# Causal attention: two units of mixes together, scores head by head with searches between, scores four units ahead

**Trace summary.** One profiled execution on the slowest core, in us unless ns is written; L12 is line 12 of the kernel. 1 busy time (PEld: TensorE's weight loads), 2 busy tenths in 40 slices (PEclk: granted clock), 3 DMA queues, 4 the chain that ended last, 5 costly groups with the idle time before them and its releaser, 6 DMA issues. The chain is left out here.

```text
span 2850.3 us, 29000 instructions
## 1 busy us (share of the span) xinstructions
PE 2514.2 (88%) x10104; PEld 1201.7 (42%) x10104; DVE 1813.5 (64%) x2559; ACT 1895.0 (66%) x1277; POOL 1777.0 (62%) x807
## 2 busy tenths in 40 slices
PE   4789998999998989998988485789999999999997
PEld 2333333334343434343333162345555455555553
DVE  6667676767676767676655374556665655656552
ACT  0699999999999999999999431223433333333343
POOL 0277777777777777777777522245656565655664
PEclk7899999999999999999999676799999999999997
DMA  4212122131221211311200003231222222222200
GB/s 136 59 38 80 36 67 50 40 80 34 51 68 36 72 46 40 80 36 46 57 12 12 8 1 89 56 72 40 56 52 45 63 51 57 51 49 53 49 20 20
DMA packets 87315, 143.02 MB, mean 50 GB/s; under 512 B 15219, under 2 KB 20851, under 8 KB 87171
## 3 DMA queue, kind: packets, MB, share of 16 engines
q1 hardware_dynamic: 87170, 141.17, 20.7%
HBM read 37.68 MB, written 27.28 MB: 23 GB/s over the span
## 5 line engine op out<-in xcount | busy, mean ns | idle before, releaser
L498 POOL TENSOR_TENSOR da_sums<-da_sums,da_weights 128x1024 f32<-128x1024 f32 x448 | 1069.2, 2387 | 171.3 <-ACT da_weights L473 134.4
L578 DVE TENSOR_SCALAR da_weights<-da_scores 128x1024 f32<-128x1024 f32 x512 | 625.3, 1222 | 371.4 <-PE da_scores L419 369.7
L1512 ACT ACTIVATE ca_weights<-ca_scores 128x512 f32<-128x512 f32 (+3 forms) x640 | 309.7, 532 | 621.4 <-PE ca_scores L1470 351.2
L434 PE MATMUL da_mixed<-da_weights,da_values 128*64 128x512 f32 x2048 | 593.6, 662 | 145.2 <-ACT da_weights L473 145.2
L1616 POOL TENSOR_TENSOR ca_sums<-ca_sums,ca_weights 128x1024 f32<-128x1024 f32 (+3 forms) x264 | 520.4, 1971 | 251.1 <-ACT ca_weights L1512 243.5
L418 PE MATMUL da_scores<-da_q_high,da_k_both 128*128 128x512 f32 x1024 | 517.2, 505 | 9.2 <-DMA da_q_low<-da_aux 5.8
L463 ACT ACTIVATE da_weights<-da_weights 128x4096 f32<-128x4096 f32 x128 | 456.4, 3614 | 101.4 <-DVE da_weights L578 101.0
L1667 DVE TENSOR_REDUCE ca_maxima<-ca_found 128x1 f32<-128x512 f32 (+3 forms) x640 | 367.8, 606 | 176.0 <-PE ca_found L1393 101.8
L471 ACT ACTIVATE da_weights<-da_weights,da_eps 128x4096 f32<-128x4096 f32 (+1 forms) x96 | 464.8, 4842 | 0.4
L473 ACT ACTIVATE da_weights<-da_weights 128x4096 f32<-128x4096 f32 (+1 forms) x96 | 457.0, 4760 | 9.1 <-ACT da_weights L471 0.4
L419 PE MATMUL da_scores<-da_q_low,da_k_both 128*128 128x512 f32 x1024 | 417.6, 408 | 0.0
(11 more groups left out here) (165 smaller groups left out, 2490.8 us busy)
## 6 DMA issues: line engine op xcount, KB each, us to landing
k_store<-da_top SPq DMA_DIRECT2D x128, 128.0 KB
da_k_both<-k_store SPq DMA_DIRECT2D x32, 512.0 KB
da_q_high<-da_top SPq DMA_DIRECT2D x128, 128.0 KB
ca_k_both<-ca_top SPq DMA_DIRECT2D x128, 128.0 KB, 2.3
ca_q_high<-ca_top SPq DMA_DIRECT2D x128, 128.0 KB, 2.3
k_store<-da_rest SPq DMA_DIRECT2D x64, 128.0 KB
da_q_low<-da_rest SPq DMA_DIRECT2D x64, 128.0 KB
ca_k_both<-ca_rest SPq DMA_DIRECT2D x64, 128.0 KB, 2.3
```

The source lines that it names most:

```text
L434: last = pe.matmul(mixed[rows, t % 2, :], values[:, p % 2, c, rows], weights[:, u % RING, half * QB:(half + 1) * QB], start=c == 0, stop=c ...
L498: pool.tensor_tensor(total, total, weights[:, u % RING, :], ALU.add).then_inc(summed, 1)
L578: dve.tensor_scalar(weights[:, g % RING, :], scores[:, g % 2, :], -2.0, 0.0, ALU.mult, ALU.max).then_inc(clipped, 1)
L1512: act.activation(weights[:, g % RING, h, c0:QB], scores[:, k % BANKS, c0:QB], ACT.Exp, scale=SCALE).then_inc(weighed, 1)
```

**Old kernel.**

| | before |
|---|---|
| median of 3 runs | 2852.45 us (2850.94 to 2854.27) |
| profiled execution, its time | 2852.25 us |
| its span | 2850.3 us |
| TensorE matmul busy | 2514.2 us (88%) |
| VectorE / ScalarE / GpSimd busy | 1813.5 / 1895.0 / 1777.0 us |
| from 1790 to 2800 us: TensorE / VectorE / ScalarE / GpSimd busy | 969.0 / 585.5 / 383.7 / 572.6 of 1010 us |
| granted TensorE clock there | 0.98 |

**Computes.**

```python
x = x + _L0_attn_ref(_layernorm(x), ...)       # distance attention, 16 heads
x = x + _L0_ffn_ref(_layernorm(x), ...)        # feed-forward with fp4 rounding
x = x + _L1_attn_ref(_layernorm(x), ...)       # causal attention: the stage of the change
x = x + _L1_ffn_ref(_layernorm(x), ...)        # Fourier feed-forward

def _L1_attn_ref(x, wq, bq, wk, bk, wv, bv, wo, bo):   # H = 16 heads of 64
    q = (x @ wq.T + bq).reshape(Bx, Sx, H, DK).transpose(0, 2, 1, 3)
    k = (x @ wk.T + bk).reshape(Bx, Sx, H, DK).transpose(0, 2, 1, 3)
    v = (x @ wv.T + bv).reshape(Bx, Sx, H, DV).transpose(0, 2, 1, 3)
    q, k = _rope(q, k)
    scores = jnp.einsum('bhqd,bhkd->bhqk', q, k)
    scores = jnp.where(causal[None, None], -jnp.inf, scores)
    attn = jax.nn.softmax(scores / math.sqrt(DK), axis=-1)
    out = jnp.einsum('bhqk,bhkd->bhqd', attn, v)
    out = out.transpose(0, 2, 1, 3).reshape(Bx, Sx, H * DV)
    return out @ wo.T + bo
```

**Change tried.** The program now takes units two at a time: both mixes, then side pieces (up to four projections; an `M` as soon as its last search is modelled as done), then the four score heads of the two units that stand four units ahead. A score atom is one head, and before each of them, and after the fourth, up to two searches are placed; before, searches stood after a mix (two) and after a score (three). A search may be placed up to 0.3 us of the model's time before its bank is free. The number of score banks, search banks, side banks and weight buffers, the matmuls and their shapes stay.

```diff
@@ -1056,7 +1056,7 @@
     RING = 8
     BANKS = 2
     SLOTS = 4
-    LAG = 2
+    LAG = 4
     FINDS = 2
     SIDES = 3
     SCALE = float(DH) ** -0.5
@@ -1133,7 +1133,9 @@
     HEAVY = ("KA", "KB", "QA", "QB", "V")
     PE_COST = {"KA": 1.0, "KB": 1.0, "QA": 1.0, "QB": 1.0, "V": 1.2, "M": 0.4, "X": 0.27, "D": 1.0, "O": 1.2}
     DVE_COST = {"KA": 0.8, "KB": 1.5, "QA": 0.8, "QB": 1.5, "V": 0.8, "M": 0.0, "X": 0.7, "D": 0.0, "O": 0.8}
-    SEARCHES = 3
+    TURNS = 4
+    SLACK = 0.3
+    SEARCHES = 2
     EARLY = 12.0
     HELD = {"KB": 4.5, "QB": 4.5, "M": 0.8, "D": 4.5}
     RATE = 1.62
@@ -1167,11 +1169,13 @@
 
     def arranged():
 
+
         rotations, searches, program = deque(), deque(), []
         for piece, due in prepared():
-            (rotations if piece[0] in HEAVY else searches).append((piece, due))
+            if piece[0] != "M":
+                (rotations if piece[0] in HEAVY else searches).append((piece, due))
         now, vector, finds, banks = 0.0, 0.0, deque([0.0] * FINDS), deque([0.0] * SIDES)
-        moved = {}
+        moved, ready, marks = {}, {}, deque()
 
         def put(piece):
             nonlocal now, vector
@@ -1185,50 +1189,62 @@
             if kind == "QB":
                 moved[piece[1]] = until + 3.0
             program.append(("P", piece))
+            if kind == "X" and piece[2] + 1 == len(groups(piece[1])):
+                marks.append(("M", piece[1]))
+                ready[marks[-1]] = until + 0.4
+
+        def look():
+
+            for _ in range(SEARCHES):
+                if not searches or searches[0][1] > main + EARLY or len(marks) > 1:
+                    break
+                if moved.get(searches[0][0][1], 1e9) > now or finds[0] > now + SLACK:
+                    break
+                put(searches.popleft()[0])
 
         def prepare(t):
             while rotations and rotations[0][0][1] <= t:
                 put(rotations.popleft()[0])
             while searches and searches[0][0][1] <= t:
                 put(searches.popleft()[0])
-
+            while marks and marks[0][1] <= t:
+                put(marks.popleft())
+
+        main = 0.0
         prepare(0)
-        program += [("S", g) for g in range(LAG)]
+        program += [("S", k) for k in range(2 * LAG)]
         later = deque()
-        for g in range(TOTAL + 8):
-            for atom in ("A", "S"):
-                h = g if atom == "A" else g + LAG
+        for g in range(0, TOTAL + 8, 2):
+            for h in (g, g + 1):
                 if h < TOTAL:
-                    if atom == "S" and where(h)[3] == 0:
-                        prepare(step_of[h])
-                    program.append((atom, h))
+                    program.append(("A", h))
                     now += 0.1 + (spans[h] - 0.1) / 2
-                    if atom == "A" and h + 1 == first[step_of[h] + 1]:
+                    if h + 1 == first[step_of[h] + 1]:
                         later.append((g + 4, ("D", step_of[h])))
-                main = starts[min(g, TOTAL)]
-                if atom == "A" and searches and searches[0][0][0] == "M" and searches[0][1] <= main:
-                    if finds[-1] + 0.4 <= now and banks[0] <= now:
...
-                        break
-                    put(searches.popleft()[0])
+            main = starts[min(g + 1, TOTAL)]
+            if marks and ready[marks[0]] <= now and banks[0] <= now:
+                put(marks.popleft())
+            if later and later[0][0] <= g and banks[0] <= now:
+                piece = later.popleft()[1]
+                put(piece)
+                if piece[0] == "D":
+                    later.append((g + 4, ("O", piece[1])))
+            for _ in range(TURNS):
+                if not rotations or rotations[0][1] > main or banks[0] > now:
+                    break
+                piece = rotations[0][0]
+                if piece[0][0] == "Q" and piece[1] >= SLOTS and g < first[piece[1] - SLOTS + 1] - LAG:
+                    break
+                put(rotations.popleft()[0])
+            for k in range(2 * (g + LAG), 2 * (g + LAG) + 4):
+                look()
+                if k < 2 * TOTAL:
+                    if k % 2 == 0 and where(k // 2)[3] == 0:
+                        prepare(step_of[k // 2])
+                    program.append(("S", k))
+                    now += 0.05 + (spans[k // 2] - 0.1) / 4
+                if k % 4 == 3:
+                    look()
         while later:
             piece = later.popleft()[1]
             put(piece)
@@ -1248,7 +1264,8 @@
         if atom == "A":
             return False
         if atom == "S":
-            return where(what)[3] == 0 and piece[1] <= step_of[what] and piece[0] in ("KB", "QB", "M")
+            begins = what % 2 == 0 and where(what // 2)[3] == 0
+            return begins and piece[1] <= step_of[what // 2] and piece[0] in ("KB", "QB", "M")
         if next_in_bank(piece) == what or what[0] == "O" and piece == ("D", what[1]):
             return True
         if what[0] in ("KB", "QB") and piece[0] in ("KB", "QB"):
@@ -1449,9 +1466,11 @@
             else:
                 project_out(piece)
 
-        def score(g):
+        def score(k):
+
+            g, h = divmod(k, 2)
             t, p, j, u, c0 = where(g)
-            if u == 0:
+            if u == 0 and h == 0:
                 pe.wait_ge(aux_moved[t % 2], 16 * AUX_MOVES * (t // 2 + 1))
                 for kind in range(2):
                     pe.wait_ge(rest_moved[kind], 16 * REST_MOVES * (t + 1))
@@ -1460,18 +1479,16 @@
                 if j == 0 and p < 2:
                     pe.wait_ge(k_filled, 2 * p + 2)
             keys = slice(u * P, (u + 1) * P)
-            for h in range(2):
-                k = 2 * g + h
-                if k >= BANKS:
...
-                    last = pe.matmul(out[:, c0:c0 + P], identity_b[:, :], masks[:, 0:P], start=False, stop=True)
-                last.then_inc(score_full, 1)
+            if k >= BANKS:
+                pe.wait_ge(weighed, k - BANKS + 1)
+            out = scores[:, k % BANKS, :]
+            pe.matmul(out[:, c0:QB], k_both[:, p % 2, h, 0, keys], q_high[:, t % SLOTS, h, c0:QB],
+                      start=True, stop=False)
+            last = pe.matmul(out[:, c0:QB], k_both[:, p % 2, h, 1, keys], q_low[:, t % SLOTS, h, c0:QB],
+                             start=False, stop=u < 4 * j)
+            if u >= 4 * j:
+                last = pe.matmul(out[:, c0:c0 + P], identity_b[:, :], masks[:, 0:P], start=False, stop=True)
+            last.then_inc(score_full, 1)
 
         def mix(g):
             t, p, j, u, c0 = where(g)
@@ -1501,16 +1518,15 @@
             act.wait_ge(side_full[bank], n + 1)
             return side[:, bank, :], side_free[bank]
 
-        def weigh(g):
+        def weigh(k):
+            g, h = divmod(k, 2)
             c0 = where(g)[4]
-            if g >= RING:
+            if g >= RING and h == 0:
                 act.wait_ge(mixing, g - RING + 1)
                 act.wait_ge(summed, g - RING + 1)
-            for h in range(2):
-                k = 2 * g + h
-                act.wait_ge(score_full, k + 1)
-                act.activation(weights[:, g % RING, h, c0:QB], scores[:, k % BANKS, c0:QB], ACT.Exp,
-                               scale=SCALE).then_inc(weighed, 1)
+            act.wait_ge(score_full, k + 1)
+            act.activation(weights[:, g % RING, h, c0:QB], scores[:, k % BANKS, c0:QB], ACT.Exp,
+                           scale=SCALE).then_inc(weighed, 1)
 
         def round_keys(t):
             bank = bank_of(("KB", t))[0]
@@ -1573,7 +1589,7 @@
             elif atom == "S":
                 weigh(what)
                 scored += 1
-                while open_pieces and open_pieces[0][0] < scored - 1:
+                while open_pieces and open_pieces[0][0] < scored - 2:
                     run_piece(open_pieces.popleft()[1])
             else:
                 open_pieces.append((scored, what))
@@ -1722,7 +1738,7 @@
                 end(open_pieces.popleft()[1])
             if atom == "S":
                 scored += 1
-                while open_pieces and open_pieces[0][0] < scored - 2:
+                while open_pieces and open_pieces[0][0] < scored - 4:
                     end(open_pieces.popleft()[1])
             elif atom == "P":
                 begin(what)
```

**Outcome.** Slower: a run takes 1.1% more time than it did.

The changed kernel takes 2884.92 us (median of four runs, 2879.51 to 2886.7) against 2852.11 us for the kernel before (four runs too): slower by 33 us, ratio 1.0111 with a 95% interval of 1.0093 to 1.0128. That lies above the range of the prediction and on the other side of it.

The account below looks back on a forecast made before the run. TensorE was taken to set the pace in the causal stage: 2852 us, less 50 for saved switching, plus 25 for waits on score banks, gave 2827 us, range 2798 to 2860 (faster 0.72, same 0.10, slower 0.18).

Parts of the forecast that it names:

- The searches, forecast as free: Causal stage: with a search after each score head a pair of units loses nothing; the sum held no search wait.
- the forecast's sentence on how it might go the other way: Causal stage: bunched searches wait for VectorE or leave heads bare in all 160 pairs; 74 us lost against 50, about 2876.
- The wait for score banks, forecast as 25 us: Four score heads through two banks: third needs first's exponential; 0.46 us lost in a third of 160 pairs, 25 us.
- Saved switching, forecast as 50 us: TensorE, causal stage: one 0.31 us trip into the mix and back per two units, 160 trips fewer, 50 us saved.
- The lead of four units, forecast as hardly paying: Causal stage: the longer lead before mixes hardly pays, since mixes seldom wait now; no us in the sum.
- The reason given for the trip: TensorE switches between fp32r scores and searches and fp32 mixes and side pieces; estimated 0.31 us per trip.

**Why the prediction was wrong.**

**The main cause.** The change put the score heads and searches of two units close together, behind two mixes, while scores and searches still have two banks each. TensorE then waits for the exponential that frees a score bank and for VectorE's reduction that frees a search bank. The complete changed kernel lost 33 us (2884.9 against 2852.1). With the exponential and the reduction cut short to 32 columns it took 2798.9 us, and the kernel before, cut in the same way, 2830.0 us: the loss of 33 us turns into a gain of 31. The two waits thus cost the changed kernel some 64 us more than the kernel before. They can't be split exactly, because one takes over when the other goes: the exponential's share is 16 us while the reductions have their full length and 34 us when they are short; that of the searches is 30 and 48 us. From the fifth of the stage's 32 steps on, where the granted clock was 1.00 in all these runs, the shares are 19 and 35 us, and 25 and 41 us.

**The searches, forecast as free: the step that failed.** The sum took the searches for a filler of the gaps between heads and gave their own wait no price. In the program 278 of the 640 searches stand before the first head of a group of four, 166 after the fourth and only 188 between (8 more belong to the very first step). In the trace of the changed kernel two of them meet VectorE still busy with earlier reductions, four in a row of 2.39 us, and hold up the mixes behind them by 0.26 us. The reductions shortened alone took 45 us off the changed kernel and 15 us off the one before, and of these 15 next to nothing from the fifth step on (854.1 us against 854.6). That VectorE was busy for only 118.4 of 200 us in mid-stage before the change said nothing here: its work arrives in bunches. The searches' wait for VectorE stood only in the forecast's sentence on how it might go the other way, which named 2876 us, the figure nearest to the measured one. That nearness is luck: its 74 us were reckoned from heads without searches in all 160 pairs of units, and 83 of the 160 groups are so.

**The wait for score banks, forecast as 25 us: about the right size, from two figures that were both too low.** The step held that without a search between the heads a pair of units loses 0.46 us (0.37 us of waiting and 0.09 us that no row is given for), that a search after each head takes the loss away, and that a third of the 160 pairs is bare, with nothing between its heads. In the trace two units without searches or pieces took 4.52 us; by their rows they would take about 3.91 without the wait, so they lose about 0.61 us. With exponential and reduction cut short they took 4.10 us. The program has 83 groups of four heads with nothing between them out of 160, a half and not a third; 45 of them lie on the diagonal, where heads are shorter; what a pair loses there was not read. Cutting the exponential short gave 16 to 34 us more in the changed kernel than in the one before, and it left a part of the wait. That 25 us lies between these is luck. That the wait is real is also seen with nothing left out: moving the searches from ahead of the first head to between the second and the third in 46 of the 83 groups gained 12 us (2872.6 us).

**Saved switching, forecast as 50 us: it is there, its size is open.** The forecast took a trip of TensorE from score matmuls into a mix and back for 0.31 us, and counted 160 trips fewer. Two mixes in a row took 1.87 us where two single ones took 2 x 1.01, and the rows of a bare pair put the whole trip at about 0.37 us (4.28 - 3.91, an estimate). Of the 50 us, 31 were seen as a net gain with both waits cut short. That net still contains the wait that the short exponential leaves in a bare pair (4.10 us instead of about 3.91) and whatever the lead of four units costs, so the saving itself is likely larger than 31 us; by how much was not run. The reason given for the trip, the change between fp32r and fp32, is not what the rows show on the way out of a mix (last section).

**The lead of four units, forecast as hardly paying: nearly right.** It paid nothing: given that lead alone, the kernel before took 2858.3 us, 6.5 us more, a fifth of the loss. How much of this the changed kernel pays isn't shown; its first mix of the stage came at 1755.4 us, against 1757.6 before and 1762.0 with the lead alone.

**What to carry to other kernels.**

Grouping like work to save switches also groups the demand on whatever it goes through: count the banks and the round trip of one bank (here 0.85 us to the exponential and 0.55 us for it, against 1.03 us for the two heads that cover it, 0.34 + 3 x 0.23) before counting the switches saved. Price each shared buffer in the new order, also that of an engine that is idle 40% of the time on average. To find the worth of two waits that cover for each other, take away each alone and both together, in the kernel before too: here, with either taken away alone the changed kernel was still 17 or 3 us behind, and with both it was 31 us ahead. And look where along the stage a control gains: most of the 15 us that the shorter reductions gave the kernel before fell in the first four steps, where the granted clock differed too.

**What the runs showed of the hardware.**

A mix uses half of the array's columns for each head (128*64 in the rows), a score or search the whole array (128*128). A mix before another took 0.86 us (1.87 - 1.01), before the denominator's 128*64 matmuls 0.91 us (2786.65 to 2787.56 in the kernel before), before a score 1.01 us. The Trainium skill's page "TensorEngine Tiling (Array Packing)", section "Key Properties", says that changing the tiling mode drains TensorE; the trace fits that, with 0.10 to 0.15 us more for a mix that ends in such a change here. The prediction put the cost down to the change between fp32r and fp32. On the way out of a mix the rows speak against that: ahead of an output projection, which is fp32 like the mix but uses the whole array, a mix took the same 1.01 us as ahead of an fp32r score.

```profile
2796.06 1.08 PE L1485 MATMUL ca_mixed<-ca_weights,ca_values 128*64 128x512 f32 x4
2797.07 1.16 PE L1425 MATMUL ca_side<-ca_head_o,ca_outputs 128*128 128x128 f32 x8
```

On the way into a mix shape and type change together, and they were not tried apart.

In the pair shown of the changed kernel, the wait for a score bank cost more than the idle time up to the next start: after it the first matmul of the head held the next one back 0.34 us (2816.39 to 2816.73) instead of 0.23 us.
